# Delta-rule stage of a four-layer kernel: places of operations changed in its start, its groups and its end

## The chip, the cores and the metric

The kernel is one launch on the 8 cores of a Trainium2 chip. Each core has five engines with queues of their own: TensorE (PE; its weight loads are PEld), VectorE (DVE), ScalarE (ACT), GpSimd (POOL) and SyncE (SP, which here issues DMAs). They meet only at semaphores: `then_inc` on an instruction, `wait_ge` ahead of another. The metric is the device time in microseconds of the slowest core.

## The reference, cut to what matters

Four layers, each `x = x + s * silu(f)` with `s` from a mixer and `f` from a feed-forward part, both fed by `xn = layernorm(x)`. The change is in the second layer and at its border to the third. Its mixer is a gated delta rule with 16 value heads and 8 key heads of width 128:

```
fused = xn @ w_qkv.T;  beta = sigmoid(xn @ w_beta.T);  alpha = exp(-exp(log_A) * softplus(xn @ w_alpha.T + dt_bias))
fused = silu(causal_conv4(fused));  q, k, v = split(fused);  q, k = l2_norm(q), l2_norm(k)
for each token:  S = S * a;  u = (v - k @ S) * b;  S = S + outer(k, u);  o = q @ S
s = (silu(xn @ w_gate.T) * rms_norm(o)) @ w_out.T
f = (gelu_tanh(xn @ Wg.T) * (xn @ Wu.T)) @ Wd.T        # Wg, Wu, Wd unpacked from 4-bit codes and scales
x = x + s * silu(f);  xn = layernorm(x)                # mean and variance of each row of 256
```

A core works on one sequence of 512 tokens.

## The kernel before, in words

`delta_rule_and_mlp` holds the whole second layer. The order of every engine's work is written out by hand; there is no planner. The 512 tokens are CH = 4 chunks of 128. The heads are taken in NG = 4 groups (`gi`) of four value heads and two key heads, and the groups follow one another without a barrier, each with a quarter of the feed-forward part beside it.

A group goes through these steps on PE, and the other engines answer each:

- Eight projections of 128 columns by 512 tokens: `project(0)` to `project(3)` (keys and queries) at the end of the group before (in the first group at its start), `project(4)` to `project(7)` (values) inside the first inversion. ACT takes each out of PSUM (`tap`, L1198), DVE adds the other three taps of the convolution (`conv`, three instructions of L1545), ACT applies `silu` (L1203).
- Key rows turned (`k_tok`, L930), Gram matrices (`gram`, L881), sums of squares for the norms (`squares`, L945); DVE makes the strictly lower matrices L (`build_l`, L1559 to L1563) and the masked query-key matrices (`build_a`), POOL clears their upper halves (`lower`, `upper`) and copies columns for each level (`first_columns`, L1445).
- Two inversions of triangular matrices, `inverse(0)` for chunks 0 and 1, `inverse(1)` for chunks 2 and 3, each of seven levels `s` with two lanes `j`. A level is a chain: PE makes W's product (L905, L909), DVE masks it to W (L1594; at level 0 L1589), PE multiplies by X (L919), DVE subtracts (L1607; at level 0 L1601). Other work is placed in the level by `middle_first(s)`, `beside_first(s)`, `middle_second(s)` and `beside_second(s)`, defined on each engine: in `inverse(0)` the value projections, the output gate's projections (`project_gate`, L865, ACT's `gate`, L1233), decays and convolutions; in `inverse(1)` the feed-forward products (`mlp_up`, `gelu`, `hidden`), the value rows turned (`v_tok`, L939, scaled by DVE at L1651) and the recurrence of chunks 0 and 1 (`key_state` L1021, `query_state`, `solve`, `read_and_grow`).
- The tail: the recurrence of chunks 2 and 3, `out_norm` (L1061), `out` (L1071: the output projection, added by DVE's `add`, L1703 or L1706), and the next group's first projections.

`mlp_down(gi - 1, t)` (L973), the down projection of the group before, stands at the start of a group; the last group has its own in its tail. `take_unit` (DVE, L198 and L199), `unpack_unit` (ACT) and `finish_unit` (POOL) unpack the next group's 4-bit weights in six units; SP's `load_codes` brings their codes and scales in, behind the loads of the projection weights in SP's queue (L810 to L818).

Two waits of the code matter to the steps below. `key_state(0)` on PE waits until DVE has scaled the value rows of all four chunks, and `v_tok(3)` reuses the bank of `v_tok(0)`:

```
if c == 0:
    pe.wait_ge(sig["vt"], at("vt", CH))        # key_state
if c == 3:
    pe.wait_ge(sig["vt"], at("vt", 1))         # v_tok
```

In the first group the gates' rates go through a chain of small operations first (`gates`, `rates`, `running_sums`, `rows_of_sums`), PE's share of it standing behind the four projections. The layer ends with `gates_of_row` on ACT, `update_of_row` on DVE, clearing of semaphores and a barrier of all engines; the third layer begins with `norm_rows` on DVE (statistics L104 to L109, square root on ACT L125, five small operations, the normed rows L119).

Of the kernel before, what the change touches and what calls it, by code (L numbers as in the profile page):

```python
# [12 lines left out]
ALU = mybir.AluOpType  # L13
# [6 lines left out]
CH = S // P  # L20
NT = B * CH
# [77 lines left out]
def norm_rows(dve, g, n):  # L99

    sig, x, xn = g["ln_sig"], g["x"], g["s"]
    st, mv, std, rstd, r2 = (n[k] for k in ("st", "mv", "std", "rstd", "r2"))
    for t in range(NT):
        dve.bn_stats(st[:, t, :], x[:, t, :]).then_inc(sig["stats"], 1)  # L104
        if t >= 1:
            dve.wait_ge(sig["stats"], t)
            dve.bn_aggr(mv[:, t - 1, :], st[:, t - 1, :]).then_inc(sig["meanvar"], 1)
    dve.wait_ge(sig["stats"], NT)
    dve.bn_aggr(mv[:, NT - 1, :], st[:, NT - 1, :]).then_inc(sig["meanvar"], 1)  # L109
# [12 lines left out]
def norm_deviation(act, g, n):  # L122

    act.wait_ge(g["ln_sig"]["meanvar"], NT)
    act.activation(n["std"][:], n["mv"][:, :, 1], ACT.Sqrt, bias=g["eps"][:, 0:1]).then_inc(g["ln_sig"]["std"], 1)  # L125
# [41 lines left out]
def packed_mlp(nc, ctx, g):  # L167
# [8 lines left out]
    v["sig"] = signals(nc, ctx, "nv", "load next code sgn part mag v1 v2 v3 done ab gelu h down acc up_silu up_sg")  # L176
# [78 lines left out]
def mamba_and_experts(nc, g, d, E, M, weights, packed):  # L255
# [7 lines left out]
    with ExitStack() as ctx:  # L263
# [29 lines left out]
        with nc.Block() as block:  # L293
# [124 lines left out]
            def _(act):  # L418
                norm_deviation(act, g, norm)
# [244 lines left out]
def delta_rule_and_mlp(nc, g, d, following, packed):  # L664
# [22 lines left out]
    with ExitStack() as ctx:  # L687
# [107 lines left out]
        with nc.Block() as block:  # L795
            @block.sync
            def _(sp):
# [28 lines left out]
            def _(pe):  # L826
# [12 lines left out]
                def running_sums():  # L839

                    pe.wait_ge(pre["la"], NG)
                    pe.matmul(ps[1][:, 0:NG * NC], tri, early["la"], start=True, stop=True).then_inc(pre["sp"], 1)
                    pe.wait_ge(pre["cum"], 1)
# [4 lines left out]
                for gi in range(NG):  # L848
# [152 lines left out]
                    def beside_first(s):  # L1001

                        if s == 0:
                            if gi:
                                mlp_down(gi - 1, 3)
# [1792 lines left out]
```

## Time and profile before

| | |
|---|---|
| median of 3 runs | 901.95 us (900.35 to 987.65) |
| the profiled execution | 900.38 us; span of its slowest core (core 5) 898.6 us |
| spans of the 8 cores | 893.4 to 898.6 us |
| PE busy | 779.5 us, 87% of the span |
| DVE busy | 635.7 us, 71% |
| ACT busy | 477.3 us, 53% |
| POOL busy | 283.2 us, 32% |

The table is the head of the profile's page. "Busy" counts an engine's own instructions, so a busy share is an average over stages that have different limits; what a wait costs is read where it stands. The second layer runs from about 134 us to 646 us of the span: the first group's first inversion starts at 174, and the groups' boundaries (first `mlp_down`) lie at 289.9, 408.4 and 526.8 us. So a group takes 118.5 us.

### The profile page before, as it was taken

The page shows a single profiled execution, that of the slowest core. Times are in us where ns is not written, and L with a number is a line of the kernel's source. Part 1 is how long each engine was busy: PE and PEld are TensorE (multiplying, and loading weights), DVE is VectorE, ACT ScalarE, POOL GpSimd, SP SyncE. Part 2 cuts the span into 40 slices and gives each one's busy share as a digit, 9 for nine tenths or more (in the row PEclk, how much of TensorE's full clock was granted, in tenths as well). Part 3 has the DMA queues.
Part 4 walks back from the last instruction along what each step waited for, and adds up shares of the span by engine and source line. Part 5 has one row for each costly group of instructions (what it writes and reads, how often), then busy time and mean ns, then how long its engine had stood idle before and what let it go on. Part 6 is the DMA issues. An engine that isn't in the chain of part 4 may idle for free. (4 is left out here: it accounts for less than half of the span.)

```text
span 898.6 us, 12443 instructions; the slowest of 8 cores (893.4 to 898.6 us)
## 1 busy us (share of the span) xinstructions
PE 779.5 (87%) x4067; PEld 585.2 (65%) x4067; DVE 635.7 (71%) x1449; ACT 477.3 (53%) x962; POOL 283.2 (32%) x354
## 2 busy tenths in 40 slices
PE   4589966588899988999979999899588999899998
PEld 2244424455896757967669767699465887667777
DVE  5999986976567967778767688655436666668862
ACT  4666614774467755577655686433333333355552
POOL 1165410739366463564536535400110000000000
PEclk9889996699999999999999999999888999799999
DMA  7000004003110003000030040000098400300000
GB/s 199 23 1 0 1 0 124 1 1 89 31 24 24 1 0 120 24 1 24 0 119 24 1 104 1 1 1 1 29 355 265 153 1 1 106 0 1 1 1 12
DMA packets 17439, 41.99 MB, mean 47 GB/s; under 512 B 7392, under 2 KB 8960, under 8 KB 15328
## 3 DMA queue, kind: packets, MB, share of 16 engines
q1 hardware_dynamic: 15712, 30.86, 12.1%
q0 software_dynamic: 1664, 10.34, 3.3%
q8 instruction: 33, 0.54, 0.2%
q14 instruction: 30, 0.25, 0.1%
HBM read 36.67 MB, written 0.26 MB: 41 GB/s over the span
## 5 line engine op out<-in xcount | busy, mean ns | idle before, releaser
L1545 DVE SCALAR_TENSOR_TENSOR dr_qkv<-bank,dr_cw,dr_qkv 128x511 f32<-128x511 f32 (+2 forms) x96 | 71.4, 747 | 7.6 <-ACT dr_qkv L1198 5.0
L1275 ACT ACTIVATE dr_X<-bank 128x256 f32<-128x256 f32 x96 | 36.0, 385 | 68.5 <-PE bank L905 68.4
L919 PEld LDWEIGHTS bank<-dr_W,dr_X 128*128 128x128 f32 x384 | 49.5, 194 | 25.1 <-DVE dr_W L1594 19.2
L854 PE MATMUL bank<-xn_fm,dr_wq 128*128 128x512 f32 x128 | 63.0, 621 | 0.0
L919 PE MATMUL bank<-dr_W,dr_X 128*128 128x128 f32 x384 | 53.0, 282 | 10.3 <-DVE dr_W L1594 10.3
L508 POOL TENSOR_TENSOR ma_dbx<-ma_u,ma_b_row 128x512 f32<-128x512 f32 x32 | 43.1, 1352 | 53.6 <-DVE ma_h L610 34.7
L1445 POOL COPY dr_Lc<-dr_L 128x256 f32<-128x256 f32 x96 | 53.9, 611 | 0.0
L1919 PE MATMUL bank<-e_part,e_w 128*128 128x512 f32 (+1 forms) x200 | 52.8, 407 | 0.6 <-DVE shared L2112 0.6
L610 DVE TENSOR_TENSOR_SCAN ma_h<-ma_da,ma_dbx 128x512 f32<-128x512 f32 x32 | 45.7, 1428 | 1.5 <-POOL ma_dbx L508 0.4
L327 PE MATMUL bank<-ma_hc,ident 128*128 128x512 f32 x64 | 35.5, 640 | 11.7 <-DVE ma_hc L575 11.6
L1919 PEld LDWEIGHTS bank<-e_part,e_w 128*128 128x128 f32 (+1 forms) x200 | 36.9, 193 | 8.9 <-DVE shared L2112 1.2
L1594 DVE TENSOR_TENSOR dr_W<-bank,dr_same 128x256 f32<-128x256 f32 x96 | 37.4, 416 | 6.3 <-PE bank L909 5.6
L2007 ACT ACTIVATE e_hp<-shared 128x512 fp32r<-128x512 f32 (+1 forms) x25 | 15.8, 632 | 47.6 <-DVE shared L2112 47.6
L1607 DVE TENSOR_TENSOR dr_Yb<-dr_Ya,bank 128x256 f32<-128x256 f32 x48 | 20.2, 422 | 29.1 <-PE bank L919 28.6
L865 PE MATMUL bank<-xn_fm,dr_wg 128*128 128x512 f32 x64 | 30.9, 606 | 8.1 <-ACT dr_gt L1233 8.1
L1071 PE MATMUL bank<-dr_wo,dr_o 128*128 128x256 f32 x128 | 31.1, 385 | 7.3 <-DVE s_mix L1706 3.1
L2366 POOL MEMSET mla_wv<- 128x512 f32 x1 | 0.5, 524 | 115.3 <-POOLq L49 115.3
L854 PEld LDWEIGHTS bank<-xn_fm,dr_wq 128*128 128x128 f32 x128 | 23.6, 199 | 20.1 <-issue 19.8
L2109 DVE TENSOR_TENSOR shared<-shared,bank 128x512 f32<-128x512 f32 (+1 forms) x25 | 17.2, 687 | 24.6 <-PE bank L1919 23.4
L1416 POOL TENSOR_SCALAR_AFFINE_SELECT dr_L<-dr_L 128x512 f32<-128x512 f32 x16 | 10.6, 663 | 72.7 <-DVE dr_L L1563 72.7
L1945 PE MATMUL bank<-e_w,e_hp 128*128 128x256 f32 (+1 forms) x200 | 32.2, 306 | 1.0 <-DVE e_hp L2061 1.0
L957 PE MATMUL bank<-xn_fm,nv_wgt 128*128 128x256 f32 x128 | 32.9, 380 | 0.0
(402 smaller groups left out, 2202.6 us busy)
## 6 DMA issues: line engine op xcount, KB each, us to landing
e_w<-in_e_w POOLq DMA_DIRECT2D x4, 1328.0 KB, 20.1
dr_wq<-in_dr_wq SPq DMA_DIRECT2D x4, 1024.0 KB, 6.1
e_w<-in_e_w POOLq DMA_DIRECT2D x1, 2560.0 KB, 28.3
e_w<-in_e_w SPq DMA_DIRECT2D x1, 2048.0 KB, 11.0
dr_wg<-in_dr_wg SPq DMA_DIRECT2D x4, 512.0 KB, 7.8
dr_wo<-in_dr_wo SPq DMA_DIRECT2D x4, 512.0 KB, 3.8
mla_wo<-in_mla_wo SPq DMA_DIRECT2D x1, 2048.0 KB, 12.4
mla_wqn<-in_mla_wqn SPq DMA_DIRECT2D x1, 1536.0 KB, 8.9
```

The costliest lines, as they stand in the source:

```text
L327: pe.matmul(y_ps[k][:], ident[:], hc[:, i % 4, :], start=(n == 0), stop=(n == NS - 1)).then_inc(sig["y_used"], 1)
L508: pool.tensor_tensor(dbx[:, i % 4, :], u[:, k, :], b_row[:, n % 3, :], ALU.mult).then_inc(sig["dbx"], 1)
L610: dve.tensor_tensor_scan(h[:, i % 2, :], da[:, i % DA, :], dbx[:, i % 4, :], 0.0, ALU.mult, ALU.add).then_inc(sig["h"], 1)
L854: last = pe.matmul(ps[TILE[i]][:], wq[:, k, i * P:(i + 1) * P], xn_fm[:, k, :], start=(k == 0), stop=(k == K2 - 1))
L919: last = pe.matmul(ps[WB[j]][:, HW + q * P:HW + (q + 1) * P], X[:, j, q, :], W[:, j, of_pair(q)], start=True, stop=True)
L957: last = pe.matmul(ps[MLP][:, n * HS:(n + 1) * HS], w_[:, gi % 2, k, f * P:(f + 1) * P], xn_fm[:, k, z_ * HS:(z_ + 1) * HS], start=(k == 0 ...
L1275: act.activation(X[:, j].rearrange("p q n -> p (q n)"), ps[XB[j]][:, 0:HW], ACT.Copy).then_inc(sig["xt"], 1)
L1445: pool.tensor_copy(Lc[:, j, s - 1, :].rearrange("p (h n b) -> p h n b", h=HG, n=1 << s), L[:, c].rearrange("p h (b two n) -> p h two n b", ...
L1545: ins = dve.scalar_tensor_tensor(out=qkv[:, i, n:], in0=ps[TILE[i]][:, 0:S - n], scalar=cw[:, i, 3 - n:4 - n], in1=qkv[:, i, n:], op0=ALU. ...
L1594: dve.tensor_tensor(blocks(W[:, j]), blocks(ps[WB[j]][:, 0:HW]), bc(same[s - 1][:], 2, 1 << s), ALU.mult).then_inc(sig["w"], 1)
L1919: last = pe.matmul(ps[2 * (u % 2) + n][0:rows(u), :], l, r, start=(i == 0), stop=(i == len(terms) - 1))
L1945: last = pe.matmul(half_bank(4, t), part_, w2[0:rows(u), u, :], start=(u == 0 and t % 2 == 0 and n == 0), stop=(u == NU - 1 and n == 1), s ...
```

## The change

The signals are unchanged but for one (`up_x`) and a second set for the norm. The computation is unchanged. What moves:

- First group: PE does the running sums between `project(1)` and `project(2)`, their rows before `project(3)`; `k_tok` goes ahead of `decay_rows`. DVE does conv(0) and conv(1) ahead of `rows_of_sums`. ACT goes silu(0), silu(1), key squares, k_tok, a table load, decays, silu(2), silu(3), squares.
- Start of the later groups: `squares(3)` ahead of `mlp_down(2)`; no wait for L ahead of the inversion (it stands ahead of `project(4)`); `mlp_down(3)` between the two lanes of level 0.
- First inversion: conv(4)'s third tap goes to level 3; gate(0) and silu(4) change places; gate(2) goes to level 5; conv(7) starts in the middle of level 6.
- Second inversion: `v_tok(3)` goes to level 1 on PE and DVE.
- Tail: `take_unit(4)` and `take_unit(5)` go behind more of DVE's queue; `out_norm(3)` goes ahead of `out(2)`.
- SP: the first two `load_codes` of a group are issued earlier in the queue.
- Border: rows of x are updated one by one inside the tail of the last group, the next norm's statistics and square root follow at once, before the barrier; the third layer's `norm_rows` skips them.

```diff
@@ SP, in the loop over gi
+                    load_codes(sp, packed, d, NK * (gi + 1))
                     sp.wait_ge(sig["proj"], at("proj", CT))
                     sp.wait_ge(sig["gproj"], at("gproj", HG))
                     sp.dma_start(wq[:], d["dr_wq"][gi + 1]).then_inc(sig["wq_in"], 16)
                     sp.dma_start(wg[:], d["dr_wg"][gi + 1]).then_inc(sig["wg_in"], 16)
+                    load_codes(sp, packed, d, NK * (gi + 1) + 1)
                     sp.wait_ge(sig["conv"], at("conv", CT))
                     sp.dma_start(cw[:], d["dr_cw"][gi + 1]).then_inc(sig["cw_in"], 16)
-                    for i in range(NK):
-                        load_codes(sp, packed, d, NK * (gi + 1) + i)
+                    load_codes(sp, packed, d, NK * (gi + 1) + 2)
@@ PE
                                         last = pe.transpose(ps[WB[j]][:, h * P:(h + 1) * P], L[:, c, h, :], ident[:])
+                                    if pair == 0 and j == 0 and gi:
+                                        last.then_inc(sig["w_ps"], 1)
+                                        mlp_down(gi - 1, 3)
+                                        continue
...
                         if s == 1:
                             pe.wait_ge(nv["acc"], at("acc", 0))
                             decay_rows(gi, 2)
+                            pe.wait_ge(sig["l0"], at("l0", 2))
                             project(4)
...
                     def middle_second(s):
+                        if s == 1:
+                            v_tok(CH - 1)
                         mlp_up(s)
...
-                        for i in range(QK):
-                            project(i)
-                        running_sums()
+                        project(0)
+                        project(1)
+                        sums_by_column()
+                        project(2)
+                        sums_by_row()
+                        project(3)
...
                     gram(1, False).then_inc(sig["kk_ps"], 1)
+                    squares(3)
                     if gi:
                         mlp_down(gi - 1, 2)
-                    squares(3)
-                    pe.wait_ge(sig["l0"], at("l0", 2))
...
+                    if more:
+                        out_norm(3)
+                        out(2)
+                    else:
+                        out(2)
+                        out_norm(3)
@@ ACT, first group
                         act.wait_ge(sig["cw_in"], 16)
                         tap(0)
+                        unpack_unit(act, packed, 0, EARLY_UNITS)
+                        decay_of_start()
                         tap(1)
-                        decay_of_start()
                         tap(2)
+                        tap(3)
                         unpack_unit(act, packed, 0, EARLY_UNITS + 1)
-                        tap(3)
+                        silu(0)
+                        silu(1)
+                        key_square(0)
+                        key_square(1)
+                        k_tok(0)
+                        k_tok(1)
+                        act.preload_act_table_set("natural_log_exp_and_others")
                         decays(0, 0)
                         decays(0, 1)
-                        silu(0)
-                        silu(1)
+                        silu(2)
+                        silu(3)
+                        square(2)
+                        square(3)
                         first_halves()
@@ ACT, beside_first
                         elif s == 3:
                             tap(5)
-                            silu(4)
+                            gate(0)
                         elif s == 4:
                             tap(6)
-                            gate(0)
+                            silu(4)
                         elif s == 5:
                             silu(5)
                             gate(1)
                             tap(7)
+                            gate(2)
                         elif s == 6:
                             silu(6)
-                            gate(2)
                             gate(3)
@@ ACT, end of the layer
+                norm_deviation(act, g, g["next_norm"], g["ln_next"])
@@ DVE
+                            middle(s)                  # in inverse, between the W's and the subtractions
...
                         elif s == 2:
                             build_a(2)
-                            conv(4)
+                            conv(4, taps=(1, 2))
                         elif s == 3:
+                            conv(4, taps=(3,))
                             build_l(3)
                             build_a(3)
+                        elif s <= 5:
+                            conv(s + 1)
                         else:
-                            conv(s + 1)
+                            conv(7, taps=(3,))
...
+                    def middle_first(s):
+                        if s == 6:
+                            value_rates()
+                            conv(7, taps=(1, 2))
@@ DVE, beside_second
                         if s == 0:
-                            for c in range(CH):
+                            for c in range(CH - 1):
                                 v_tok(c)
                         elif s == 1:
+                            v_tok(CH - 1)
                             residue(0)
@@ DVE, tail of a group (more)
                     gated(1)
-                    if more:
-                        take_unit(dve, packed, gi + 1, 4)
                     add(0)
                     grow(2)
                     gate(2)
                     if more:
-                        take_unit(dve, packed, gi + 1, 5)
+                        take_unit(dve, packed, gi + 1, 4)
                     residue(3)
                     add(1)
                     gated(2)
                     if more:
+                        take_unit(dve, packed, gi + 1, 5)
                         conv(0, then)
                     gate(3)
-                    add(2)
                     conv(1, then, (1, 2))
                     gated(3)
+                    add(2)
                     conv(1, then, (3,))
@@ DVE, end of the layer
+                        for t in range(CH - 1):
+                            gate_row(t)
+                        for t in range(CH - 1):
+                            update_row(t)
                     add(3)
...
-                update_of_row(dve, g["x"], s_out, nv, gate_)
+                gate_row(CH - 1)
+                row_statistics(dve, g["ln_next"], g["x"], g["next_norm"], 0)
+                update_row(CH - 1)
+                for t in range(1, CH):
+                    if t == CH - 1:
+                        dve.wait_ge(nv["up_x"], CH)
+                    row_statistics(dve, g["ln_next"], g["x"], g["next_norm"], t)
@@ third layer, DVE
-                norm_rows(dve, g, norm)
+                norm_rows(dve, g, norm, False)         # and ahead of the memsets
```

`row_statistics` is the old statistics loop's body for one row block: `bn_stats` of block t and `bn_aggr` of block t - 1. `gate_row` and `update_row` are the bodies of `update_of_row`.

## Rows read from the trace of the kernel before

**Rows 1.** Spans of two cores and mean granted TensorE clock.
```profile
core 5: 898.6 us, clock 0.950
core 6: 898.3 us, clock 0.956
```
**Rows 2.** Waits of PE, 291.6 to 410 us: us in total, times, longest.
```profile
PE bank L865 <- ACT dr_gt L1233: 2.0, 2, 1.6
PE bank L919 <- DVE dr_W L1594: 1.7, 2, 0.9
PE bank L1071 <- DVE s_mix L1706: 1.5, 1, 1.5
PE bank L939 <- DVE dr_vtok L1651: 1.5, 1, 1.5
PE bank L897 <- DVE dr_L L1563: 1.0, 1, 1.0
PE bank L1071 <- DVE dr_o L1696: 0.5, 1, 0.5
PE bank L939 <- ACT dr_qkv L1203: 0.4, 1, 0.4
```
**Rows 3.** Stretches: length; busy PE, PEld, DVE, ACT, POOL; PEclk, DMA, GB/s.
```profile
158.50:175.60 17.10, 9.19 (x32) 5.73 (x30) 15.21 (x32) 15.74 (x31) 13.15 (x15) 0.54 0.01 1
165.00:173.00 8.00, 6.83 (x20) 4.55 (x20) 7.72 (x20) 7.35 (x13) 5.16 (x5) 0.50 0.00 0
291.60:337.00 45.40, 41.29 (x232) 29.94 (x231) 35.82 (x95) 27.74 (x63) 25.17 (x48) 1.00 0.00 1
```
**Rows 4.** Timeline, tail of a group, DVE: start, us, instruction, [idle before].
```profile
388.00 1.49 DVE L199 TENSOR_SCALAR nv_sg<-nv_code 128x512 int32<-128x512 int32 x1
```
**Rows 5.** Timeline, levels 0 and 1 of the first inversion, second group, DVE.
```profile
302.18 1.48 DVE L1601 TENSOR_TENSOR dr_Ya<-ident,dr_W 128x256 f32<-128x256 f32 x2
...
307.40 0.74 DVE L1594 TENSOR_TENSOR dr_W<-bank,dr_same 128x256 f32<-128x256 f32 x2
```
**Rows 6.** The same stretch, PE.
```profile
307.93 1.09 PE L919 MATMUL bank<-dr_W,dr_X 128*128 128x128 f32 x8
```
**Rows 7.** Timeline, levels 0 and 1 of the second inversion, second group, DVE.
```profile
343.34 2.48 DVE L1651 TENSOR_TENSOR dr_vtok<-bank,dr_be_all 128x512 f32<-128x512 f32 x4
347.54 0.43 DVE L198 TENSOR_SCALAR nv_m<-nv_code 128x512 int32<-128x512 int32 x1 [1.71 <-DMA shared<-in_nv_gate_s]
...
349.44 0.87 DVE L1607 TENSOR_TENSOR dr_Yb<-dr_Ya,bank 128x256 f32<-128x256 f32 x2 [0.47 <-PE bank L919]
```
**Rows 8.** The same stretch, PE.
```profile
349.69 1.03 PE L1021 MATMUL bank<-dr_state,dr_qkv 128*128 128x256 f32 x4
```
**Rows 9.** Timeline, start of the first group, PE.
```profile
165.30 1.94 PE L930 MATMUL bank<-ident,dr_qkv 128*128 128x128 f32 x8 [6.40 <-ACT dr_qkv L1203]
```
**Rows 10.** The same stretch, ACT: one of its two table loads, and the norms' last step.
```profile
162.71 1.28 ACT L1203 ACT_TABLE_LOAD   x1
...
174.33 1.24 ACT L1329 ACTIVATE bank<-bank,dr_qb 128x512 f32<-128x512 f32 x2
```
**Rows 11.** Timeline, first group, second inversion, PE of core 5.
```profile
228.55 1.88 PE L919 MATMUL bank<-dr_W,dr_X 128*128 128x128 f32 x8 [2.25 <-DVE dr_W L1594]
```
**Rows 12.** The same place on core 6.
```profile
230.41 1.05 PE L919 MATMUL bank<-dr_W,dr_X 128*128 128x128 f32 x8
```
**Rows 13.** POOL's column copies for the first group's second inversion.
```profile
218.73 6.72 POOL L1445 COPY dr_Lc<-dr_L 128x256 f32<-128x256 f32 x12
```
**Rows 14.** Timeline, border of the layers, DVE.
```profile
644.51 1.43 DVE L160 TENSOR_TENSOR x_res<-x_res,nv_hid 128x256 f32<-128x256 f32 x4
647.49 0.14 DVE L2064 MEMSET e_vals<- 128x96 f32 x1 [1.55 <-PEq L49]
...
651.18 1.39 DVE L119 TENSOR_SCALAR s_mix<-x_res,ln_mv,ln_rstd 128x256 f32<-128x256 f32 x4
```
**Rows 15.** The same border, ACT: the square root.
```profile
649.84 0.30 ACT L125 ACTIVATE ln_std<-ln_mv,eps 128x4 f32<-128x4 f32 x1 [1.16 <-DVE ln_mv L109]
```

More of the change, by code:

```diff
@@ L96, in norm_scratch, with row_statistics, norm_rows @@
     return {"st": sb("st", [P, NT, 6]), "mv": sb("mv", [P, NT, 2]), "std": sb("std", [P, NT]), "rstd": sb("rstd", [P, NT]), "r2": sb("r2", [P, NT])}
-def norm_rows(dve, g, n):
-    sig, x, xn = g["ln_sig"], g["x"], g["s"]
[L102 to L109, printed above, removed]
+def row_statistics(dve, sig, x, n, t):
+    dve.bn_stats(n["st"][:, t, :], x[:, t, :]).then_inc(sig["stats"], 1)
+    if t >= 1:
+        dve.wait_ge(sig["stats"], t)
+        dve.bn_aggr(n["mv"][:, t - 1, :], n["st"][:, t - 1, :]).then_inc(sig["meanvar"], 1)
+    if t == NT - 1:
+        dve.wait_ge(sig["stats"], NT)
+        dve.bn_aggr(n["mv"][:, t, :], n["st"][:, t, :]).then_inc(sig["meanvar"], 1)
+def norm_rows(dve, g, n, statistics=True):
+    sig, x, xn = g["ln_sig"], g["x"], g["s"]
+    mv, std, rstd, r2 = (n[k] for k in ("mv", "std", "rstd", "r2"))
+    if statistics:
+        for t in range(NT):
+            row_statistics(dve, sig, x, n, t)
     dve.wait_ge(sig["std"], 1)
@@ L175, in packed_mlp @@
         v[n] = g["shared"][:, i * 2 * NV_CW:(i + 1) * 2 * NV_CW].rearrange("p (r n) -> p r n", n=NV_CW)
-    v["sig"] = signals(nc, ctx, "nv", "load next code sgn part mag v1 v2 v3 done ab gelu h down acc up_silu up_sg")
+    v["sig"] = signals(nc, ctx, "nv", "load next code sgn part mag v1 v2 v3 done ab gelu h down acc up_silu up_sg up_x")
     return v
@@ L418, in _ @@
             def _(act):
-                norm_deviation(act, g, norm)
+                norm_deviation(act, g, norm, g["ln_sig"])
                 act.preload_act_table_set("natural_log_exp_and_others")
@@ L1154, in _ @@
                         project(1)
-                    out(2)
-                    out_norm(3)
+                    if more:
+                        out_norm(3)
+                        out(2)
+                    else:
+                        out(2)
+                        out_norm(3)
                     if more:
@@ L1533, in decay_of_start, with gate_row, update_row @@
                     po.link(dve.tensor_tensor(flat_cols(nbg[:]), flat_cols(nbg[:]), flat_cols(be_all[:]), ALU.mult))
+                def gate_row(t):
+                    dve.wait_ge(nv["up_silu"], t + 1)
+                    dve.wait_ge(sig["y"], CH * (NG - 1) + t + 1)
+                    dve.tensor_tensor(gate_[:, t, :], gate_[:, t, :], s_out[:, t, :], ALU.mult).then_inc(nv["up_sg"], 1)
+                def update_row(t):
+                    dve.wait_ge(nv["up_sg"], t + 1)
+                    dve.tensor_tensor(g["x"][:, t, :], g["x"][:, t, :], gate_[:, t, :], ALU.add).then_inc(nv["up_x"], 1)
                 for gi in range(NG):
@@ L1710, in beside_second @@
                         if s == 0:
-                            for c in range(CH):
+                            for c in range(CH - 1):
                                 v_tok(c)
                         elif s == 1:
+                            v_tok(CH - 1)
                             residue(0)
@@ L1732, in _ @@
                         running_sums()
+                        dve.wait_ge(sig["cw_in"], 16)
+                        dve.wait_ge(pre["part"], 16 * len(steady))
+                        conv(0)
+                        conv(1)
                         rows_of_sums()
                         decay_of_start()
-                        dve.wait_ge(sig["cw_in"], 16)
-                        dve.wait_ge(pre["part"], 16 * len(steady))
-                        for i in range(QK):
-                            conv(i)
+                        conv(2)
+                        conv(3)
                     def key_sums():
@@ L1812, in _ @@
                     if more:
+                        add(2)
+                    if more:
                         conv(1, then, (3,))
+                    else:
+                        for t in range(CH - 1):
+                            gate_row(t)
+                        for t in range(CH - 1):
+                            update_row(t)
                     add(3)
@@ L2015, in _ @@
                 act.wait_ge(sig["lg"], 1)
+                act.wait_ge(sig["order"], 4)
                 act.activation(vals[:, :, 0:E], ps[LG][:, 0:CH * E].rearrange("p (t e) -> p t e", t=CH), ACT.Sigmoid).then_inc(sig["score"], 1)
@@ L2419, in _ @@
                 st = Steps(act, pre["order"])
-                norm_deviation(act, g, norm)
+                norm_deviation(act, g, norm, g["ln_sig"])
                 act.preload_act_table_set("natural_log_exp_and_others")
@@ L2642, in program @@
             g["layer"] = 2
+            g["ln_sig"], g["ln_next"] = g["ln_next"], g["ln_sig"]
             latent = latent_weights(nc, layers, d)
```

58 lines of the change are left out of this document (28 added, 30 removed).

## The prediction, made before the changed kernel ran

> **What bounds the kernel now.** I read the spans of the cores first: cores 5 and 6 end within 0.3 us of each other [rows 1], so a gain counts only if both have it. Then the waits of PE over one whole group, 118.5 us long [rows 2]. These seven rows sum to 8.6 us, and PE has no other wait above 0.2 us there; the busy time of a first inversion is 41.3 us of 45.4 on PE and 35.8 on DVE, at full granted clock [rows 3]. So PE sets the pace of a group, with a wait wherever DVE or ACT answers late, and DVE is next with little to spare. A wait taken away is worth its length only as far as the engine that was late has other work to give way to; so I walked each place through the timelines of PE, DVE and ACT, asking what is late next. All sums are made against the profiled execution (900.38 us; its slowest span 898.6 plus 1.8 around it), which lies 1.6 us under the median of the three runs.
>
> **The parts, per group.**
> - *Tail, out(1).* PE waits 1.5 us for add(0) [rows 2], which stands behind take_unit(4), whose second half ends at 388.00 + 1.49 = 389.5 [rows 4]; add(0) follows it. With take_unit(4) behind gate(2), add(0) is ready when PE comes: −1.5. What moves back is ACT's unpacking (about 2 us later) and, through it, gated(2); PE has two projections to do meanwhile, so it costs nothing while those stand there. out(2) waited 0.5 [rows 2]; after the swap with out_norm(3) the wait is out(3)'s, for add(2), which now follows gated(3): 0.1 stays, −0.4. A group's tail: −1.9, in three groups.
> - *Start, L.* The 1.0 us wait at L897 goes [rows 2]. But between the end of level 0 (302.18 + 1.48 = 303.66) and the first W of level 1 (307.40) DVE has 3.7 us of unbroken work, and PE took that W at 307.93, when its first half was just 0.1 us old [rows 5, 6]. Nothing in the diff takes work off DVE here, and DVE itself starts earlier only by the tail's 1.9. So the wait reappears as about 1.0 us at L919, level 1: ±0. Bounds: −1.0 if DVE found slack, +0.3 if its order (norms ahead of level 0) bites.
> - *First inversion.* Of the two 0.9 us waits at L919, one stands at level 3, behind conv(4). One tap of three moved behind it is worth 0.75: −0.8. It lands ahead of level 4, where DVE by my walk is 0.2 us ahead of PE. The gate waits (L865, 0.4 and 1.6): ACT's gate(0) and gate(2) come ahead of the copies and silus that delayed them, and PE's next need of those copies is over 1 us away: −2.0.
> - *Second inversion.* conv(7) is done 1.5 us sooner, so the 0.4 us wait for silu goes: −0.4. The 1.5 us wait of v_tok(3) for v_tok(0) goes: −1.5. The second L919 wait (0.9, precisely 0.8) is DVE standing 1.71 us for a scale's DMA before it masks W [rows 7]; SP now issues that load a whole inversion earlier: −0.8.
> - *What is added there.* key_state(0) waits for all four value rows. Before, it began 1.0 us after its L919 at 349.69 [rows 8]. Now DVE scales row 3 only after level 1's subtractions, 349.44 + 0.87 = 350.31, and after hidden(1), about 0.4 (a product of half that row's work) [rows 7]; then 2.48 / 4 = 0.62 for the row: 351.2 to 351.3, against 349.69 for PE: +1.6. Behind it PE's whole queue stands. So the wait of v_tok(3) is moved, not removed. Bounds: 0 to +2.0.
>
> Middle groups: −1.9 − 0.8 − 2.0 − 0.4 − 1.5 − 0.8 + 1.6 = −5.8 each. The last group has neither that tail nor the DMA wait: −3.1.
>
> **First group.** DVE's convolutions come sooner, but ACT sets this start: from 158.5 to the norms' last exponential at 174.33 + 1.24 = 175.6 it is busy 15.74 of 17.1 us [rows 3, 10]. The new order has the same work plus two table loads, because silu, decays, silu and logarithm alternate: 2 x 1.28 [rows 10]. It also waits for PE's turned keys, which now stand between silu(1) and the key squares: the first half of the 1.94 us row [rows 9] and hand-overs, about 1.3 to 1.6. By my walk it begins 0.9 sooner (157.6). New end: 157.6 + 17.1 + 2.6 + 1.6 = 178.9, so +3.3; PE's last sums of squares then run at half clock as they did (0.50 in 165 to 173 [rows 3]). Bounds: 0 (had DVE been the bound) to +6. The Trainium skill, "ScalarE: Activation LUTs", What ACT_TABLE_LOAD costs, puts a switch at about 2.66 us, of which 1.28 is the load and the rest a drain; by it the start would lose 2.8 us more and the time would be about 885.1. The trace speaks against it here: two loads stand in a stretch with 1.36 us of idle time in all, so I take 1.28.
>
> Then tail −1.9, level 3 and gates −2.8, silu −0.4, v_tok(3) against key_state ±0. PE reaches the second inversion's level 1 earlier than before relative to POOL, whose column copies (12 in 6.72 us, begun 218.73 [rows 13]) start 3.3 us later: +1.0, bounds 0 to +2. The DMA wait is 2.25 us on core 5, followed by 1.88 us for eight matmuls at the low clock where core 6 takes 1.05 and waits for nothing [rows 11, 12]: −3.0 on core 5, 0 on core 6. Sum: −3.8 and −0.8.
>
> **Border.** Before, the last update ends at 644.51 + 1.43 = 645.94, the barrier takes 1.55, and the normed rows begin at 651.18, 3.7 us after it [rows 14]; 1.3 of these lie behind the square root [rows 15]. Now three rows are updated while PE does the last out, statistics of one run between, and the square root ends about 646.3; with the barrier 647.8; plus 1.0 of small operations: rows begin at 648.9, −2.3. Two table loads there are hidden as before. Bounds: −3 to 0.
>
> **Sum.** Core 5: −3.8 − 5.8 − 5.8 − 3.1 − 2.3 = −20.8. On core 6 the first group's DMA term is 0: −0.8 − 5.8 − 5.8 − 3.1 − 2.3 = −17.8, so it is the last: 898.3 − 17.8 + 1.8 = **882.3**. The signalling edges (up_x, the second norm set) and the earlier code loads cost nothing: SP sat in waits, and its queue has nothing urgent behind them (the next projection weights wait on PE as before).
>
> **The rivals.**
> - *More new waits.* I found a fit under 0.5 us at four places (W of level 4 behind the moved tap; W of level 2 in the second inversion behind the added row of v_tok; residue(3) behind take_unit(4); squares(2) on ACT's square). If three of them fail by the size of the moved operation (0.6 to 0.75 us, [rows 4, 7]), each group gives back about 2.2: 4 x 2.2 = 9, time 891. For it: DVE busy 79% in the first inversion. Against: each fit closes by my walk. Chance 0.26.
> - *The change does what it says.* No wait in key_state, no loss at start or for POOL, the L wait truly gone: 17.8 + 3.3 + 4 x 1.6 + 1.0 = 28.5, time 871.6. For it: some order on DVE may be looser than I see. Against: the two named waits of the code. Chance 0.21.
> - *Slower: the low clock lasts.* In the first group PE works in bursts, with a wait of 6.4 us [rows 9] that grows to about 8, at 0.50 in 165 to 173 [rows 3]; which is the 1.2 GHz level. If the high level then came late, each microsecond of PE work costs a second one: a whole first inversion has 41.3 us of it [rows 3], time 882.3 + 41.3 = 923.6. It decides once PE has 17.8 us more of work at the low level than before. Against: the mean of 0.54 over 158.5 to 175.6 [rows 3] lies above 0.50, so the clock was up again by 175 although PE had hardly worked for 8 us. The Trainium skill, "TensorE: Matmul & The Clock Gate", What's actually happening, says that the throttled state is the default and activity releases it; by that rule such a stretch ends with the inversion's dense work, and the trace agrees. Chance 0.06.
>
> **How the numbers follow.** My forecast, 882.3 with a range of its own of 877 to 888, has 0.47. A change of 2% (18 us, to 883.9) is about what a measurement tells from none; the forecast lies just past it, so I count 0.29 of it as faster and 0.18 as same. The first rival is same, the second faster, the third slower: faster 0.50, same 0.44, slower 0.06. The range runs from the second rival to the first: 871 to 893.
>
> **What would show each step.** In the waits of PE for a middle group: s_mix, gate and silu rows gone; a row at L1021 for vtok of about 1.6 us; a row at L919 for W of about 1.0 at level 1 and none for level 3; group length 112.7 instead of 118.5. In the first group four table loads on ACT before the norms' last exponential, and its end near 178.9 instead of 175.6. At the border, the square root before the barrier and normed rows 2.3 us sooner. Wrong it would be if the group length stayed above 116, or if L1021 showed no wait.

## The result, and the profile after

| | before | after |
|---|---|---|
| median | 900.49 us (3 runs, 900.35 to 901.95) | 889.65 us (4 runs, 888.8 to 891.9) |
| profiled execution | 900.38 us | 888.8 us, slowest core 6 at 887.1 |
| a middle group (median of 16) | 118.4 us | 115.3 us |
| last output product to the end (median of 8 cores) | 255.6 us | 253.1 us |

The ratio is 0.9882, interval 0.9865 to 0.9899: 1.2% faster, 10.8 us between the medians. Between the profiled executions, which the forecast was made against, it is 11.6 us of 18.1. Comparisons here leave out executions in which one die ran slow, such as a fourth one of before, 987.65 us.

Answering to [rows 1], spans and mean granted clock of the same cores:

```profile
core 5: 884.5 us, clock 0.957
core 6: 887.1 us, clock 0.957
```

Answering to [rows 2], the waits of PE over core 5's second group, 286.7 to 402 us (us in total, times, longest):

```profile
PE bank L908 <- DVE dr_Y L1653: 2.4, 1, 2.4
PE bank L1035 <- DVE dr_vtok L1703: 1.5, 1, 1.5
PE bank L934 <- DVE dr_W L1639: 1.2, 2, 1.0
PE bank L1085 <- DVE s_mix L1758: 0.4, 1, 0.4
```

The gate, silu, L and first s_mix waits are gone. Two entries were forecast: 1.5 at key_state (L1035; 1.6 forecast) and 1.0 for W of level 1. The top one was not: at the start of the second inversion PE stands for the last Y of the first, where it waited 0.2 before:

```profile
PE bank L897 <- DVE dr_Y L1607: 0.2, 1, 0.2
```

VectorE and GpSimd there in after (start, us, [idle before]):

```profile
327.99 0.91 DVE L1639 TENSOR_TENSOR dr_W<-bank,dr_same 128x256 f32<-128x256 f32 x2
328.82 2.48 DVE L1814 TENSOR_TENSOR dr_be_all<-dr_be_all,dr_kr 128x16 f32<-128x16 f32 x1
331.33 1.53 DVE L1590 SCALAR_TENSOR_TENSOR dr_qkv<-bank,dr_cw,dr_qkv 128x511 f32<-128x511 f32 x2
332.90 0.75 DVE L1653 TENSOR_TENSOR dr_Y<-dr_Yb,bank 128x256 f32<-128x256 f32 x2
...
325.11 6.16 POOL L1479 COPY dr_Lc<-dr_L 128x256 f32<-128x256 f32 x12
```

`value_rates` is one multiplication of 128x16, which the diff moved to the middle of level 6. It took 0.17 us where it stood before and takes 2.48 us here: it ends with GpSimd's last column copy (325.11 + 6.16 = 331.3). Y follows 1.53 us of taps later, at 332.9.

A second thing is not in the list of waits. The start of the second inversion, on core 5 and then on core 0 (length; busy PE, PEld, DVE, ACT, POOL; granted clock, DMA share, GB/s):

```profile
333.50:337.50 4.00, 4.00 (x15) 3.43 (x16) 2.61 (x6) 1.91 (x2) 0.00 (x0) 0.57 0.94 278
...
333.30:337.30 4.00, 3.98 (x29) 3.75 (x30) 3.34 (x8) 2.30 (x3) 0.00 (x0) 1.00 0.98 331
```

Both cores had the same 2.4 us wait. Core 5 came out of it at the low level (1.2 GHz) and did half the instructions in these 4 us; its group takes 115.3 us, core 0's 113.6. In the profile of after, 14 of the 24 second inversions of groups 2 to 4 begin so; before, none.

The first start, answering to [rows 10]: four table loads as forecast, and the norms' last step.

```profile
157.74 1.28 ACT L1226 ACT_TABLE_LOAD   x1
...
163.84 1.28 ACT L1339 ACT_TABLE_LOAD   x1
...
169.34 1.28 ACT L1226 ACT_TABLE_LOAD   x1
...
173.93 1.28 ACT L1356 ACT_TABLE_LOAD   x1
...
177.72 1.24 ACT L1362 ACTIVATE bank<-bank,dr_qb 128x512 f32<-128x512 f32 x2
```

It ends at 178.96 (178.9 forecast). The border, answering to [rows 14, 15]: last update, square root, normed rows.

```profile
632.84 0.41 DVE L1578 TENSOR_TENSOR x_res<-x_res,nv_hid 128x256 f32<-128x256 f32 x1
...
634.62 0.30 ACT L132 ACTIVATE ln_std<-ln_mv,eps 128x4 f32<-128x4 f32 x1 [2.81 <-DVE ln_mv L107]
...
637.43 1.48 DVE L126 TENSOR_SCALAR s_mix<-x_res,ln_mv,ln_rstd 128x256 f32<-128x256 f32 x4
```

From the last update's end to the normed rows it is 4.2 us, 5.2 before. The wait of PE for the first normed row shows the whole gain of the border, before and after, and is the same on all 8 cores to 0.01 us:

```profile
651.65 1.98 PE L134 MATMUL bank<-ident,s_mix 128*128 128x128 f32 x8 [8.98 <-DVE s_mix L119]
...
637.90 1.99 PE L141 MATMUL bank<-ident,s_mix 128*128 128x128 f32 x8 [6.46 <-DVE s_mix L126]
```

Where core 6's time went, stretch by stretch (us; first mlp_down of each group as its boundary):

```
                               before   after   change   forecast
to the first projection         149.6   148.2    -1.4       -
first group                     140.4   141.1    +0.7     -0.8
second group                    118.0   115.3    -2.7     -5.8
third group                     118.6   115.4    -3.2     -5.8
fourth, to its last output      115.9   114.0    -1.9     -3.1
from there to the end           255.8   253.1    -2.7     -2.3
```

### The profile page after: what moved, and what is told of

Read it like the earlier page. It is cut to its first block and busy times, and to the rows that moved or that the text cites. A ratio compares the mean times of both kernels' runs of the same rounds, so it can differ in the third digit from the quotient of the medians.

```text
span 887.1 us, 12452 instructions; the slowest of 8 cores (882.0 to 887.1 us)
## 1 busy us (share of the span) xinstructions
PE 777.6 (88%) x4067; PEld 587.8 (66%) x4067; DVE 643.5 (73%) x1449; ACT 478.8 (54%) x964; POOL 283.1 (32%) x354
## 5 line engine op out<-in xcount | busy, mean ns | idle before, releaser
L865 PE MATMUL bank<-xn_fm,dr_wq 128*128 128x512 f32 x128 | 62.9, 616 | 0.0
L865 PEld LDWEIGHTS bank<-xn_fm,dr_wq 128*128 128x128 f32 x128 | 23.5, 199 | 17.5 <-issue 17.1
L972 PE MATMUL bank<-xn_fm,nv_wup 128*128 128x256 f32 x128 | 34.2, 391 | 0.0
## 6 DMA issues: line engine op xcount, KB each, us to landing
mla_wo<-in_mla_wo SPq DMA_DIRECT2D x1, 2048.0 KB, 11.6
```

The costliest lines, as they stand in the source:

```text
L865: last = pe.matmul(ps[TILE[i]][:], wq[:, k, i * P:(i + 1) * P], xn_fm[:, k, :], start=(k == 0), stop=(k == K2 - 1))
L972: last = pe.matmul(ps[MLP][:, n * HS:(n + 1) * HS], w_[:, gi % 2, k, f * P:(f + 1) * P], xn_fm[:, k, z_ * HS:(z_ + 1) * HS], start=(k == 0 ...
```

## The experiments

Times are medians of the runs compared; ratios are against runs of before on the same chip. "After" is the changed kernel; "before" with a part added is said so. Group lengths come from the profiles of all 8 cores and are sharper than the medians. The runs of before beside the first four experiments have a median of 898.2 us, against 900.5 beside the result and 899.7 or 900.5 beside the others; so the times of these four are some 2 us low when set against the 889.65 of after.

**The multiplication back in its old place.**

```diff
 def middle_first(s):
     if s == 6:
-        value_rates()
         conv(7, taps=(1, 2))
 def v_tok(c):
+    if c == 0:
+        value_rates()
```

> The changed kernel with one edit: the multiplication of the value rates (128x16, both inputs in SBUF) goes back from the middle of level 6 of the first inversion to where it stood, ahead of the first scaled value row; the two taps of conv(7) stay in the middle. In the changed kernel it takes 2.48 us in groups 2 to 4 (0.17 us before the change) and PE waits 2.42 us at the second inversion's first transposes, a wait that my prediction did not have. Theory P (VectorE's operation with two SBUF inputs is held while GpSimd runs its column copies, 12 copies in 6.16 us): in its old place GpSimd is idle, it takes 0.17 us, PE's wait falls from 2.4 to at most 0.3 us, a group from 115.3 to about 113.1 us, time 889.65 - 3 x 2.2 - 0.7 (first group, 0.87 to 0.17 us) = 882.4 us. Rival T (the taps of conv(7) in the middle are what holds PE): only its normal 0.17 us goes, the wait stays at 2.2 us, a group at 115.1, time 889 us.

881.5 us, ratio 0.9801 (0.9759 to 0.9844). All 16 middle groups take 111.4 or 111.5 us. The wait of PE in a middle group:

```profile
PE bank L908 <- DVE dr_Y L1653: 0.2, 1, 0.2
```

and the multiplication in VectorE's timeline:

```profile
339.33 0.17 DVE L1815 TENSOR_TENSOR dr_be_all<-dr_be_all,dr_kr 128x16 f32<-128x16 f32 x1
```

The taps alone cost PE nothing; the multiplication, 0.17 us of work, cost 2.2 us of wait. The group fell by 3.9, not 2.2, on the cores that had 115.3, since no second inversion of these groups begins at the low clock now.

The first group went the other way: 142.4 us (median) for 140.8, where 0.7 less was expected. Its multiplication takes 0.86 us as before. PE's wait for Y falls from 0.8 to 0.2, but its wait for GpSimd's columns behind it grows from 1.7 to 2.4:

```profile
PE bank L924 <- POOL dr_Lc L1479: 2.4, 1, 2.4
```

On six of the eight cores the granted clock is at its low level behind that wait; there the group takes 142.4 to 142.8 us, on the other two 140.8 and 141.4.

**The multiplication behind the taps.**

```diff
     if s == 6:
-        value_rates()
         conv(7, taps=(1, 2))
+        value_rates()
```

> The changed kernel with two neighbours exchanged on VectorE: in the middle of level 6 the two taps of conv(7) come first, then the multiplication of the value rates. Theory P (held until GpSimd's run of column copies ends, here 331.3 us in the second group, whenever it begins): the taps run from 328.9 to 330.4 beside the copies at their usual 0.75 us each, the multiplication begins at 330.4 and ends at 331.3, so it takes 0.9 instead of 2.5 us; PE's wait falls from 2.4 to about 0.9 us, a group to 113.8 us, time 889.65 - 3 x 1.5 = 885.1 us. Rival F (a fixed cost of 2.5 us of this operation in that place, for instance a wait for an operand of its own): it takes 2.5 us again, PE's wait and the time stay at 2.4 and 889.6 us.

881.4 us, ratio 0.983 (0.972 to 0.994). VectorE and GpSimd:

```profile
330.04 1.52 DVE L1590 SCALAR_TENSOR_TENSOR dr_qkv<-bank,dr_cw,dr_qkv 128x511 f32<-128x511 f32 x2
331.60 0.97 DVE L1814 TENSOR_TENSOR dr_be_all<-dr_be_all,dr_kr 128x16 f32<-128x16 f32 x1
...
326.32 6.22 POOL L1479 COPY dr_Lc<-dr_L 128x256 f32<-128x256 f32 x12
```

Started later, it takes 0.97 us and ends again with the copies (332.54 and 332.57). PE's wait is 0.9 as expected. The fixed cost is out: in this place the multiplication is held until GpSimd's run of copies ends. In groups 2 to 4 its end lies within 0.03 us of the run's end on all cores, in this kernel and in after. The taps, which read one input from PSUM, run beside the copies at their usual 0.75 us each. The group is 112.1 (113.8 expected, from 115.3): the low clock has gone here too, 0 of 24.

The Trainium skill, "SBUF — State Buffer", Who interferes with whom, says that a VectorE instruction with two SBUF inputs contends with a GpSimd instruction that reads SBUF; its "Summary: rules for kernel authors" says that the second one to issue fully blocks until the first finishes. The trace agrees on which operations meet. For the multiplication it differs in the length: that of after, begun at 328.82, outlasted not only the copy then running (each takes 0.4 to 0.65 us) but five more that GpSimd began after it; the measurement decides.

Not every such operation is held to the end of a run. The two subtractions of level 0 in after also have both inputs in SBUF. In the second group's first inversion they stand inside a run of the same copies and end 4 us ahead of it; they take 1.65 us, against 1.12 with GpSimd idle, and the two copies beside them take 0.9 us each instead of 0.65:

```profile
297.09 7.17 POOL L1479 COPY dr_Lc<-dr_L 128x256 f32<-128x256 f32 x12
298.55 1.65 DVE L1647 TENSOR_TENSOR dr_Ya<-ident,dr_W 128x256 f32<-128x256 f32 x2
...
335.34 1.12 DVE L1647 TENSOR_TENSOR dr_Ya<-ident,dr_W 128x256 f32<-128x256 f32 x2
```

What sets the multiplication apart from them no run here shows.

**Value row 3 scaled in the middle of level 1.**

```diff
+def middle_second(s):            # VectorE
+    if s == 1:
+        v_tok(CH - 1)
 def beside_second(s):
...
     elif s == 1:
-        v_tok(CH - 1)
         residue(0)
```

> The changed kernel with one edit: in the second inversion VectorE scales value row 3 in the middle of level 1 (between the two W and the two subtractions, where it stands idle for 1.28 us) and no longer behind the subtractions and hidden(1). It tests my term for key_state(0), a new wait of 1.6 us forecast and 1.54 us measured. If that wait is only for the scaled row: it goes, a group takes 113.8 instead of 115.3 us, the four groups give 4 x 1.5 = 6.0, time 883.6 us. Rival: something else is late next (the residue on VectorE behind decayed operands, or W of level 2) and the wait reappears on PE at another line within level 1 or 2: under 0.5 us per group, time 888 us or more.

881.3 us, ratio 0.9821 (0.9698 to 0.9945), 2.3 below what was expected (883.6); before, too, is 2.3 lower beside this run. The wait at key_state is gone and nothing took its place: 111.9 us where the clock stayed high and 113.4 where it fell, against 113.6 and 115.3. So -1.7 to -1.9 per group; 10 of 24 still begin low.

**The first start in its old order** on PE, VectorE and ScalarE (the hunks of the diff for `gi == 0` undone).

> The changed kernel with the first group's start in the old order on PE, VectorE and ScalarE (two table loads of 1.28 us in place of four ahead of the norms). In the profiles the time from the first projection to the first inversion's transposes went from 28.8 (core 5) and 27.9 (core 6) to 31.0 and 31.1 us. If the start's new order is a loss, as I forecast (3.3 us): 31.1 goes to about 28.3 us and the time falls by 2.8 us, to 886.9. Rival: the time lost there is made up later in the first group (convolutions done sooner, GpSimd's columns late anyway), so the old order gives less than 1 us: 889 us or more. Half way would say that GpSimd's copies for the second inversion, or the DMA of a scale, set that group's end.

885.97 us, ratio 0.9859 (0.9817 to 0.9902). The start takes 28.0 us instead of 31.2 (medians of the cores), the whole first group 137.2 instead of 140.8. Nothing is made up later: the new start loses 3.6 us. PE's wait for GpSimd's columns in the second inversion stays, 1.8 us (1.7 in after, none before).

**PE at work in the wait.**

```diff
 inverse(0, middle_first, beside_first)
+# eight matmuls of 256 columns into the bank that mlp_up(0) will overwrite
 inverse(1, middle_second, beside_second)
```

> The changed kernel with eight extra matmuls of 256 columns (1.7 us of PE work whose result is overwritten) between the last product of the first inversion and the transposes at which PE waits 2.4 us. They do nothing for the computation and end before the awaited Y is ready. It tests what I read from the granted clock: in the changed kernel's profile 14 of 24 second inversions (groups 2 to 4, 8 cores) begin at a clock of 0.57 to 0.64 over their first 4 us, and such a group takes 115.3 us where the others take 113.6; in the kernels without the 2.4 us wait (before, rates back, rates behind the taps) it is 0 of 24. Theory C (the low clock follows PE's standing idle): with PE at work in the wait, 0 of 24 are at the low clock, every group takes 113.6 us, the median falls by about 1.7 x 2 = 3 us to 886. Rival (something else at that place lowers the clock, such as the burst of DMAs that starts there): about half stay low, groups of 115.3 remain, time 889.6 us.

886.4 us, ratio 0.9839 (0.9819 to 0.986). The wait that is left:

```profile
PE bank L908 <- DVE dr_Y L1658: 0.6, 1, 0.6
```

and the 4 us behind it (columns as in the stretches above):

```profile
334.00:338.00 4.00, 3.44 (x23) 3.02 (x23) 3.31 (x8) 2.30 (x3) 0.00 (x0) 1.00 0.94 301
```

The awaited Y is no earlier and the kernel has 1.7 us more work, yet 0 of 24 second inversions begin low, every middle group takes 113.6 or 113.7, and the time falls by 3.3 us. The same DMAs run there (0.94 of the engines busy), so they are not the cause. The low clock comes of PE's standing idle, which is needed for it here but does not bring it every time. The four kernels with the 2.4 us wait (after; row 3 early; the old start; silus first) show it in 55 of 96 second inversions of groups 2 to 4; the nine without it, before among them, in none of 216. A long wait elsewhere does the same: behind the 2.4 us for GpSimd's columns in the first group the clock is low on 6 of 8 cores with the rates back, 4 of 8 with both repairs and 6 of 8 in the last experiment; behind the 1.9 us that this wait has with the multiplication behind the taps on 3 of 8, and behind the 1.7 us of after on none. It stood in the rows of before already: in [rows 11] a wait of 2.25 us is followed by 1.88 us for eight matmuls that take 1.05 in [rows 12].

**Silus and squares ahead of the decays in the first start.**

```diff
 k_tok(1)
+silu(2); silu(3); square(2); square(3)
 act.preload_act_table_set("natural_log_exp_and_others")
 decays(0, 0); decays(0, 1)
-silu(2); silu(3); square(2); square(3)
 first_halves()
```

> The changed kernel with its first start kept on PE and VectorE, but ScalarE does silu(2), silu(3) and their squares ahead of the decays, so that silu and logarithm no longer alternate: two table loads of 1.28 us in place of four, and the squares no longer stand behind the decays. If ScalarE sets this start, as I forecast, the norms' last exponential, at 178.96 us in the changed kernel, comes after silus, squares, one load, 3.8 us of decays and 2.6 us of norms, near 173.8; the first inversion's transposes then wait for L(1), which follows the decays: start (first projection to those transposes) 31.1 us now, 28.2 with the old order, about 27 to 27.5 with this one, time 889.65 - 3.8 = 885.9 us. Rival: VectorE's chain (key sums, L, held beside GpSimd's unpacking) sets it: 30 us or more, time 888.5.

886.0 us, ratio 0.9837 (0.982 to 0.9854). The first transposes come after 26.1 us, sooner than expected, but the norms end at 176.0, not 173.8: a load written out ahead of the logarithm is executed even though its table is in place (1.28 us), and the first halves (1.30) stand ahead of it. The first group takes 137.8 (median), -3.0. ScalarE did set this start.

**Before, with ScalarE's gates alone moved.**

> The kernel before with one part of the change alone: ScalarE's gate(0), silu(4) and gate(2) in their new places. My step said -2.0 us in each of four groups. Before the change VectorE stood idle 3.64 us ahead of level 6's subtractions, so nothing is late next if the rest stays: the two L865 waits (0.4 and 1.6 us) go, a group takes 116.4 instead of 118.5 us, time 900.6 - 8 = 892.6 us (against the runs of before of this chip -8). Rival: ScalarE's other work is late in its place (silu for the value rows, or the copies of X) and takes half of it back: -4.

891.8 us, ratio 0.9897 (0.9873 to 0.9922): -8.7 us for 8.0 forecast. The first inversion of the first group falls from 42.6 to 40.0 us: 2.0 us of waits are worth 2.6. (That group as a whole falls only from 141.3 to 140.2: its wait for the first scaled value row grows from 1.6 to 2.2 us, and on four cores the clock is low behind it.) The rows tell why. Where nothing is awaited PE begins its next group 0.89 us after the start of L919's eight matmuls, whose row says 1.05; a wait is counted from the end of that row. And the first group behind a wait takes longer (L865: 1.98 instead of 1.88). So a wait of this kernel costs about 0.26 us more than its row.

**Before, with the early code loads alone.**

> The kernel before with SyncE's part of the change alone: the first two loads of codes and scales of a group issued earlier in its queue. My step said -0.8 us in a middle group, -3.0 us in the first group on core 5 and nothing on core 6. In the profile of before the middle groups take 117.4 us on core 2, whose VectorE never waits for that DMA, and 117.9 to 119.4 on the others. If the DMA is what spreads them: all 16 middle groups take 117.4, no core has a first group of 145.0 us (140.5 to 141.5 instead), and the slowest core gains 2 to 4 us, against runs of before of this chip. Rival: the load is issued earlier but only shares its queue with the weights behind it (2 MB for the next projections), which then come late: a new wait of PE for them, 0 to +2 us.

895.7 us, ratio 0.9955 (0.9931 to 0.998), -4.0 us. All 16 middle groups take 117.4 us, the first group 140.0 to 141.1 (140.4 to 145.0 before). No wait for weights took its place.

**Before, with the border alone.**

> The kernel before with the border's part of the change alone (rows of x updated inside the last tail, the next norm's statistics and square root ahead of the barrier). My step said -2.3 us, and from the last output product to the end of the span the profiles of all 8 cores give 254.3 to 256.6 us before (median 255.6) and 252.8 to 254.0 after (median 253.1), so -2.5. If it stands by itself: 253.1 us, last group unchanged at 115.9, time -2.5 us against the runs of before. Rival: the gain needs the last group's own changes (rows ready earlier): under 1 us.

897.6 us against 899.75, but the ratio is 0.9995 (0.9957 to 1.0034): the times do not tell it from nothing, as two of its five runs stand at 903 and 905. The profile does: PE's wait for the first normed row is 6.45 or 6.46 us on all cores, 8.97 or 8.98 in the three kernels without this part, so -2.5; the last group is at 115.9 as before. From the last output product to the end it is 251.8 to 254.1 (median 253.3), -2.3 us, but that stretch is a rougher measure: its median is 254.8 with the early code loads alone and 256.7 with the gates alone, neither of which touches it (in the latter six cores have a granted clock of 0.81 for 4 to 15 us just behind the border).

**Both repairs.**

> The changed kernel with both repairs: the value rates' multiplication back in its old place (alone: groups of 111.4 us) and value row 3 scaled in the middle of level 1 (alone: the 1.5 us wait of key_state(0) gone). If they add up: 111.4 - 1.6 = 109.8 us per group, PE's waits in a middle group 1.2 (W at level 1) + 0.4 + 0.2 = 1.8 us, time 881.5 - 4 x 1.6 = 875. Rival: with PE that early GpSimd or ScalarE is late next (the unpacking of the next group's weights, the gelu copies), and less than 0.8 us per group is left: 878 or more.

872.8 us, ratio 0.9691 (0.967 to 0.9712). All middle groups take 109.6 or 109.7. There the two add up and no later engine takes anything back. In the first group GpSimd does: 140.1 us (median), 139.0 to 139.5 on four cores and 140.7 to 141.1 on the four whose clock is low behind the 2.4 us for its columns, against 139.1 with value row 3 early alone. The waits that are left in a middle group:

```profile
PE bank L934 <- DVE dr_W L1639: 1.2, 2, 1.0
PE bank L1085 <- DVE s_mix L1759: 0.4, 1, 0.4
PE bank L908 <- DVE dr_Y L1653: 0.2, 1, 0.2
```

**Both repairs and a start with two table loads** (the edit of the start above, the load ahead of the logarithm left out in the first group, `first_halves` behind the norms).

> The changed kernel with three repairs: the value rates' multiplication back, value row 3 in the middle of level 1 (both together: 872.84 us), and ScalarE's first start with two table loads: silus and squares ahead of the decays, no load ahead of the logarithm (the table is the decays' already), and the first halves of Y (1.3 us) behind the norms. With three loads the start took 26.0 us but PE then stood 2.2 us for the norms of the queries and ran at the low clock, so the first group gained 3.3 us in all. The last exponential of the norms, at 176.0 us there, comes 1.28 + 1.30 = 2.6 us sooner, at 173.5; VectorE has to build L(1) until 172.8 anyway, so I expect 2.0 of it to count: 872.84 - 3.3 - 2.0 = 867.5 us, group length 109.6 as before. Rival: GpSimd, whose column copies for the second inversion made PE wait 1.7 us in the first group already, takes this back: 869.5.

867.9 us, ratio 0.9638 (0.9602 to 0.9674): faster than both kernels, 3.6% under before. The norms end where they should:

```profile
172.32 1.24 ACT L1361 ACTIVATE bank<-bank,dr_qb 128x512 f32<-128x512 f32 x2
```

The first group takes 135.8 us (140.1 with the repairs alone, medians of the cores): -4.3 where -5.3 was expected. Counted from the first projection the norms end 4.75 us sooner than in after, but now L is late. GpSimd clears its upper halves as the last step, behind VectorE, which itself stands 2.5 us for ScalarE's decays. On core 6 PE waits:

```profile
PE bank L908 <- POOL dr_L L1451: 4.9, 2, 4.2
```

The longest of these waits is 4.2 or 4.3 us on six cores, whose first group takes 135.7 to 135.9 us, and 1.9 on the other two, whose group takes 133.9. The wait for GpSimd's columns stays at 2.4 to 2.5 us, as with the repairs alone; the clock is low behind it on the same six.

## Why the prediction came out as it did

The time lies in the range, with the right sign, but 7.4 us above the forecast.

- **The step that failed**, within a prediction whose range held, is that on the second inversion: "conv(7) is done 1.5 us sooner, so the 0.4 us wait for silu goes: −0.4". The wait went; but I did not cost what was put ahead of level 6's subtractions. With the gate waits gone VectorE had about 1.9 us there (1.52 of taps and 0.35 idle when the multiplication was back), enough for the taps and a multiplication at 0.17. Held by the copies it took 2.48: a new wait of 2.2 us, and up to 1.7 us of low clock behind it. The first rival had the kind of miss and nearly the time (891), but at none of the four places it named, and with a price of 0.6 to 0.75; that its time is near says little for it.
- **Waits were under-priced.** Without that multiplication a group takes 111.4, below the 112.7 forecast. A middle group has five waits there where before has ten (nine in [rows 2] and the 0.2 for Y), and five at 0.26 each would be 1.3, which is the difference (an estimate from the gates' run). The gates' term was -2.0 and is -2.6. By luck this hid a part of the miss: with 1.3 us less gained in each of groups 2 to 4 the time would have lain some 4 us higher (an estimate).
- **Middle-group terms that held:** the wait at key_state (1.6 forecast, 1.54), L's reappearance at W of level 1 (1.0, 0.99), silu, v_tok(3), out(1). Two were left at 0.3 and 0.4 where I had 0 and 0.1: level 3's W and out(3). The codes' DMA gave 1.0 for 0.8.
- **First group.** The start's loss was sized right, +3.3 against 3.6 by its undoing, and two table loads of 1.28 account for most of it. GpSimd's columns cost 1.7, not 1.0, and not for the reason given (a later start): with the old start it is 1.8. What I had left out is that the held multiplication (0.87 there) leaves a 0.8 us wait in this group too. Putting it back gains nothing here, as PE then waits for the columns that much longer. Core 5: -4.1 for -3.8, and that it is so near is luck, with 1.5 us of loss that the sum did not have and gains larger than their rows. Core 6: +0.7 for -0.8.
- **Border:** -2.3 forecast; by PE's wait -2.5, in the changed kernel and alone. (The "1.3 behind the square root" counts from its start; the 1.0 of small operations, from its end, is what the sum used.)
- **The third rival** asked for 17.8 us at the low level from the first start. That did not happen; the same clock came back in a small form elsewhere, 1.7 us at a time.

What stays open: why the clock fell behind the 2.4 us wait in some groups and not in others, when the wait was alike; why the multiplication is held to the end of the copies and the subtractions are not; and what is left in the best kernel's first group, where PE waits up to 4.3 us for L and 2.5 us for GpSimd's columns.

## What to carry to other kernels

A moved operation has the price of its new place, not of its old one: look at what the other engines do at that moment. An operation of VectorE with both inputs in SBUF can take far longer than its size says when it stands beside a run of GpSimd operations: here one of 0.17 us lasted as long as what was left of the run, and others lost a quarter of a microsecond each. Put such an operation where GpSimd is idle, or behind work that reads PSUM. When a wait is taken away, ask how long the engine that answers it next had been idle behind it, since that slack is what the change spends.

## What the runs showed of the hardware

- A VectorE multiplication of 128x16 took 0.17 us with GpSimd idle, 0.97 and 2.48 us beside its copies, ending with the last of them each time. Two subtractions of 128x256, both inputs in SBUF too, took 1.65 instead of 1.12 us inside such a run. Taps with one input in PSUM took 0.75 each beside the copies and away from them.
- A pause of PE of 2.4 us was followed by the 1.2 GHz level for about 3.4 us (a mean of 0.57 over 4 us) in 55 of 96 cases, and filler matmuls of no use, put into it, made the kernel 3.3 us faster. Behind a pause of 1.9 us it came in 3 of 8 first groups. In before, whose PE waits 1.8 us at most in a middle group (cores 1 and 7), the granted clock is 1.00 over all of one.
- A table load written out by hand ran for 1.28 us although its table was loaded.
